# A decoder layer on eight cores: masked scores taken out of the score matmuls, a seventeenth column in the sums over heads, and a new order of calls

**Profile.** One profiled execution on the slowest core, in us unless ns is written; L12 is line 12 of the kernel. 1 busy time (PEld: TensorE's weight loads), 2 busy tenths in 40 slices (PEclk: granted clock), 3 DMA queues, 4 the chain that ended last, 5 costly groups with the idle time before them and its releaser, 6 DMA issues.

```text
span 111.6 us, 2179 instructions; the slowest of 8 cores (110.1 to 111.6 us)
## 1 busy us (share of the span) xinstructions
PE 85.1 (76%) x820; PEld 58.2 (52%) x820; DVE 90.0 (81%) x198; ACT 57.6 (52%) x111; POOL 60.7 (54%) x66
## 2 busy tenths in 40 slices
PE   0419969999998997799999999997568400796760
PEld 0418957667666766376564665753425200466740
DVE  5968297899967999279989898999996959689951
ACT  4001048316885066639987667747771155347530
POOL 5358860005807215763979689892299380794000
PEclk9999999999999999999999999999999955569997
DMA  2898999996000000000000000000000000000011
GB/s 79 231 215 237 270 350 197 290 292 192 22 6 0 0 0 0 0 6 3 3 0 0 6 0 0 6 0 0 0 0 0 0 0 3 6 0 0 0 37 46
DMA packets 2408, 6.95 MB, mean 62 GB/s; under 512 B 268, under 2 KB 492, under 8 KB 2014
## 3 DMA queue, kind: packets, MB, share of 16 engines
q1 hardware_dynamic: 2386, 6.81, 22.1%
q10 hardware_dynamic: 12, 0.02, 0.1%
HBM read 6.59 MB, written 0.23 MB: 61 GB/s over the span
## 4 chain that ended last, share of the span: by engine, by line
PE 50%; DVE 37%; issue 6%; POOL 3%; ACT 2%; POOLq 0%; DVEq 0%
PE scores L1136 9%; PE W L976 5%; PE scores L1130 4%; PE scores L1145 4%; PE scores L1201 3%; DVE negmax L497 3%; DVE den L503 3%; PE HO L1160 2%; PE W L1095 2%; DVE xn L382 2%; DVE raw_w L540 2%; PE scores L1033 2%; DVE b_amax L546 2%; DVE b_sc L511 2%; PE HO L988 2%
## 5 line engine op out<-in xcount | busy, mean ns | idle before, releaser
L278 POOL TENSOR_TENSOR pr<-ex_room,rden 125x896 f32<-125x896 f32 x12 | 20.6, 1745 | 6.6 <-DVE rden L507 4.2
L261 POOL TENSOR_TENSOR w_t<-raw_w,w_inv 128x1024 f32<-128x1024 f32 x6 | 11.6, 1933 | 16.7 <-DVE w_inv L423 14.8
L497 DVE TENSOR_REDUCE negmax<-scores 125x56 bf16<-125x896 f32 x12 | 13.1, 1090 | 4.3 <-PE scores L1136 4.2
L266 POOL TENSOR_TENSOR q_w<-w_r,w_sc 128x1024 bf16<-128x1024 bf16 x6 | 11.4, 1912 | 6.7 <-DVE w_r L429 6.7
L787 ACT ACTIVATE ex_room<-scores 125x896 f32<-125x896 f32 x12 | 11.0, 920 | 6.3 <-PE scores L1145 5.6
L503 DVE TENSOR_REDUCE den<-ex_room 125x56 f32<-125x896 f32 x12 | 12.5, 1069 | 0.4 <-ACT ex_room L787 0.4
L1136 PE MATMUL scores<-qz,kT 64*125 64x224 f32 x96 | 12.3, 375 | 0.0
L1136 PEld LDWEIGHTS scores<-qz,kT 64*125 64x125 f32 x96 | 8.1, 183 | 4.0 <-issue 4.0
L1130 PE MATMUL scores<-bars,identb 125*125 125x448 bf16 x24 | 6.9, 371 | 0.8 <-DVE qz L490 0.8
L1145 PE MATMUL scores<-negmax,identb 125*125 125x448 bf16 x24 | 7.0, 374 | 0.5 <-DVE negmax L497 0.2
L391 DVE TENSOR_REDUCE w_amax<-raw_w 128x128 f32<-128x2048 f32 x3 | 6.8, 2259 | 0.0
(11 more groups left out here) (215 smaller groups left out, 207.6 us busy)
## 6 DMA issues: line engine op xcount, KB each, us to landing
raw_w<-ffn_w SPq DMA_DIRECT2D x3, 1024.0 KB, 14.2
aw<-a_w SPq DMA_DIRECT2D x4, 256.0 KB, 6.4
cw<-c_w SPq DMA_DIRECT2D x4, 256.0 KB, 14.2
ctxT<-ctx_t SPq DMA_DIRECT2D x2, 375.0 KB, 12.8
mask<-mask_t SPq DMA_DIRECT2D x1, 328.1 KB
xs<-x SPq DMA_DIRECT2D x1, 224.0 KB, 3.2
out<-xn SPq DMA_DIRECT2D x2, 112.0 KB, 1.9
w_t<-bias_cols ACTq DMA_DIRECT2D x1, 4.0 KB
```

Of the source, the lines that this page charges most:

```text
L261: pool.tensor_tensor(blocks(w_t[:, i % 2]), blocks(piece(raw_w, i)), spread(piece_blocks(w_inv, i), WC // BLK), ALU.mult).then_inc(s["w_t" ...
L266: pool.tensor_tensor(blocks(piece(q_w, i)), blocks(w_r[:, i % 2]), spread(piece_blocks(w_sc8, i), WC // BLK), ALU.mult).then_inc(s["w_q"], 1)
L278: pool.tensor_tensor(pr[:, kc, :, q].rearrange("p h t -> p t h"), ex[:, i % 4], rden[:, i].unsqueeze(2).to_broadcast([KP, HALF, H]), ALU.m ...
L497: dve.tensor_reduce(negmax[:, i], scores[0:KP, 2 * r:2 * r + 2, 0:8 * HALF].rearrange("p j (t h) -> p t j h", h=8), AX.XY, ALU.max, negate ...
```

**Timings so far.**

| what | value |
|---|---|
| median of 3 runs | 113.12 us (112.87 to 113.28) |
| the profiled execution, its own time | 113.31 us |
| its span, slowest core (core 1) | 111.6 us |
| spans of the eight cores | 110.1 to 111.6 us |
| busy, PE / DVE / ACT / POOL | 85.1 / 90.0 / 57.6 / 60.7 us |
| DVE's share of the span | 81% |
| chain that ended last, by engine | PE 50%, DVE 37% |

**Computes.**

```python
def _L0_xattn_ref(query, key, value, mask, Wq, bq, Wk, bk, Wv, bv, Wo, bo):
    ...
    energy = jnp.einsum('bhqd,bhkd->bhqk', Q, K) / scale
    energy = jnp.where(mask == 0, jnp.asarray(NEG_INF, energy.dtype), energy)
    attention = jax.nn.softmax(energy, axis=1)
    x = jnp.einsum('bhqk,bhkd->bhqd', attention, V)
    x = x.transpose(0, 2, 1, 3).reshape(B, -1, D_MODEL)
    ...
x = x + _L0_attn_ref(_layernorm(x, axis=-1), ...)
x = x + _L0_xattn_ref(_layernorm(x, axis=-1), ctx_1024, ctx_1024, mask_Bx1xSxS2_if1, ...)
x = x + _L0_ffn_ref(_layernorm(x, axis=-1), ...)
```

**Patch.** Masking is done in another way. The bars are gone from `score`, so that its first product starts each bank. The mask tile itself is turned in place into `even`, f32: 1/16 where the mask is zero, else 0. The ring `ex` gets seven slots (`SLOTS`) with a seventeenth column behind the 16 heads; `sinks(n)` on ACT fills that column with `even` times 2^64, for seven steps at once and then for the five that are left. `head_sum` sums 17 columns, so that a masked pair has a huge sum and its weights become zero. The share that a masked pair is to have, 1/16 of the value for each head, comes from `evenly(b)` on PE: the product of `even` with the values, ahead of the batch's `heads`, into the same bank. For it `values(n)` on ACT also writes the values once without gaps (`v_flat`). Some tiles move into the room of others (`a_ex`, `downT`, `x_t` and others).

```diff
-BARRED = -2.0 ** 100
+SLOTS = 7
+OPEN, SINK = 1.0 / H, 2.0 ** 64
...
-        ex = ex_room[0:KP].rearrange("p (i t h) -> p i t h", i=4, h=H)
+        ex = sb("ex", [KP, SLOTS, HALF, H + 1])
...
-        bars = sb("bars", [KP, B, NKC, TOK], BF16)
+        even = mask[:].bitcast(FP32)
...
-                    dve.tensor_scalar(bars[:], mask[:], 0, BARRED, ALU.is_equal, ALU.mult).then_inc(s["masks"], 1)
+                    dve.tensor_scalar(even, mask[:], 0, OPEN, ALU.is_equal, ALU.mult).then_inc(s["masks"], 1)
...
                 def head_sum(i):
                     dve.wait_ge(s["exp"], i + 1)
-                    dve.tensor_reduce(den[:, i], ex[:, i % 4], AX.X, ALU.add).then_inc(s["sum"], 1)
+                    if i % SLOTS == 0:
+                        dve.wait_ge(s["sinks"], i // SLOTS + 1)
+                    dve.tensor_reduce(den[:, i], ex[:, i % SLOTS], AX.X, ALU.add).then_inc(s["sum"], 1)
...
                     act.wait_ge(s["v_ps"], n + 1)
+                    act.copy(v_flat[b][:, chunks[0]:chunks[-1] + 1].rearrange("p c d -> p (c d)"), W1[0:KP, 0:len(chunks) * D])
...
+                def sinks(n):
+
+                    act.wait_ge(s["masks"], 1)
+                    count = min(SLOTS, STEPS - n * SLOTS)
+                    if n:
+                        act.wait_ge(s["sum"], count + (n - 1) * SLOTS)
+                    at = even.rearrange("p b c (u t) -> p (b c u) t", u=2)
+                    act.activation(ex[:, 0:count, :, H], at[:, n * SLOTS:n * SLOTS + count], ACT.Identity, scale=SINK
+                                   ).then_inc(s["sinks"], 1)
+
                 def exp(i):
                     act.wait_ge(s["less"], i + 1)
-                    wait(act, s["prob"], i - 3)
+                    wait(act, s["prob"], i + 1 - SLOTS)
...
-                    for j in range(2):
-                        pe.matmul(scores[0:KP, 2 * r + j, 0:8 * HALF], identb[0:KP, 0:KP],
-                                  bars[:, b, kc, u * HALF:(u + 1) * HALF].unsqueeze(2).to_broadcast([KP, HALF, 8]),
-                                  start=True, stop=False, skip_group_check=True)
...
+                def evenly(b):
+
+                    pe.wait_ge(s["v"], 2 * b + 2)
+                    if b == 0:
+                        pe.wait_ge(s["masks"], 1)
+                    ps = ho.take("oT", b + 1)
+                    for kc in range(NKC):
+                        for m in range(NE):
+                            pe.matmul(ps[:, m * TOK:(m + 1) * TOK], v_flat[b][:, kc, m * P:(m + 1) * P], even[:, b, kc],
+                                      start=(kc == 0 and m == 0), stop=False, skip_group_check=True)
...
                 constants()
+                keep_warm(8, mid)
                 self_inputs()
-                keep_warm(6, w1)
+                keep_warm(8, ho)
```

More of the change, by code:

```diff
@@ L307, in _ @@
                 weight_units(4)
+                weight_units(5)
+                weight_product(3)
                 normalise(0)
@@ L601, in _ @@
                 weight_amax(2)
-                masks()
                 weight_rounded(0)
                 self_outputs(0)
+                weight_clipped(0)
+                masks()
                 self_outputs(1)
-                weight_clipped(0)
                 variance(1, 0)
-                weight_top(1, 2)
                 variance(1, 1)
                 cross_inputs(0)
+                weight_top(1, 2)
+                cross_inputs(1)
                 weight_scales(1, 2)
-                cross_inputs(1)
+                queries()
                 weight_rounded(1)
-                queries()
                 weight_clipped(1)
@@ L617, in _ @@
                 key_max(1)
+                weight_rounded(2)
+                weight_rounded(3)
+                weight_clipped(2)
+                weight_clipped(3)
                 head_sum(0)
-                weight_rounded(2)
-                weight_clipped(2)
                 key_max(2)
@@ L849, in _ @@
                 weight_halves(1)
+                residual(1, 1)
+                keys(2)
                 values(2)
[L851 to L853 removed]
                 inputs(0)
                 weight_copy(0)
+                sinks(0)
                 queries(0)
                 weight_halves(2)
+                weight_halves(3)
                 inputs(1)
+                keys(3)
                 exp(0)
@@ L901, in _ @@
                 gated(3)
+                weight_copy(4)
                 hidden_T(0)
-                hidden_T(1)
-                weight_copy(4)
                 weight_copy(5)
@@ L1263, in _ @@
                 inputs(1)
-                keep_warm(14, ho)
+                key(3)
                 score(0)
@@ L1272, in _ @@
                 less_max(2)
-                carry(0)
+                evenly(0)
                 less_max(3)
+                weight_T(1)
                 score(4)
@@ L1281, in _ @@
                 score(7)
+                carry(0)
                 less_max(6)
+                less_max(7)
                 heads(0, 0)
-                less_max(7)
-                heads(0, 1)
                 score(8)
                 score(9)
+                heads(0, 1)
                 less_max(8)
+                less_max(9)
                 heads(0, 2)
-                weight_T(2)
-                less_max(9)
+                weight_T(3)
                 project(0)
@@ L1294, in _ @@
                 score(11)
+                value(3)
                 less_max(10)
-                weight_T(3)
+                evenly(1)
                 less_max(11)
-                value(3)
+                inputs_T(0)
                 heads(1, 0)
-                inputs_T(0)
                 gate_up(0)
```

129 lines of the change are left out of this document (61 added, 68 removed).

**Estimate beforehand.** Bound: a ring of PE, DVE and ACT to some 72 us, bars on PE, then a serial feed-forward part. The 2.3 us left at the end gave 111.0 profiled, 110.8 from the median; forecast 110.9, range 109.5 to 113.0.

**Effect.** The edit saved 2.9% of the run time.

The changed kernel takes 109.84 us (median of 4 runs, 109.72 to 110.36) against 113.19 (112.87 to 113.28) for the kernel before on the same chip: ratio 0.971 [0.968, 0.975], 3.3 us less. The forecast was 110.9. The profiled execution took 110.36 us, the highest of the four, with a span of 108.6 us on core 5. A program on all eight cores has a second, slower state in some of its executions (`e1_order` took 115.1 us in two of them and 119.4 in two others, where cores showed a clock of 0.82), and all times and ratios here are of the faster one.

A forecast was written before the change was run, and what follows sets the result against it.

The forecast's parts named there:

- the ring: Cross-attention loop of PE, DVE and ACT, up to some 72 us; forecast to gain 1.0 us by step 7, 2.1 by step 9.
- the forecast's own range: Whole kernel: 110.2 to 111.9 us, from other costs of evenly, the sums and normalise.
- the stated one: Whole kernel: 109.5 to 113.0 us, meant to hold 8 in 10, taking in faster early projections and delays at POOL's port.
- the early clock: Rival, early projections: new warming matmuls bring full clock sooner on all cores, another 1.0 to 1.5 us gone, 109.7; chance 0.13.
- Up to the first score, 0.4: Ahead of the cross-attention loop: first scores complete at 46.8 instead of about 47.15, 0.4 us gained.
- `evenly` 1.3, sums +67 ns, flat copies 0.58 and 0.35: Added work: evenly on PE 1.3 us a batch, each DVE sum +67 ns, ACT's gap-free value copies 0.58 and 0.35.
- The port, 0.45 and 0.25 "in the count": DVE's weight_rounded(2) and weight_rounded(4) meet POOL's products on the shared port, costing 0.45 and 0.25 us.
- DVE becomes the bound, with PE 0.7 behind it: Cross-attention loop: a pair of steps costs DVE 4.3 us and PE 3.6, so DVE sets the pace.
- The seven slots cover `normalise(0)` at 58.1: POOL's normalise(0) starts late, near 58.1 us, but no exponential before step 7 waits for it.
- Behind the ring: Feed-forward part: input_units(0) at 73.05, hidden(0) at 80.9, second input_units at 88.3; 2.3 us gained to the end.
- the port and queue: Rival: waits at POOL's port and queue give the gain back, 113.0 to 113.2 us; chance 0.17.
- The falling clock: Rival: PE, less busy in the cross-attention loop, drops to half clock, 115.8 us, or 112 if only in the tail; chance 0.13.

The follow-up runs named there:

- e1_order: Changed kernel's new order of calls without its masking: bars, four slots and 16-column sums as before; ratio 1.0165 to the kernel before.
- e11_halfbars: Changed kernel with one product of zeros, of a bar's size, put on PE ahead of every score; ratio 0.9877 to the kernel before.
- e5_ring4: Changed kernel with exp(i) waiting for normalise(i - 4), as in a ring of four slots; ratio 0.9994 to the kernel before.
- e4_max11: Changed kernel with key_max(11) ahead of input_units(0), as before the change; ratio 0.9772 to the kernel before.
- e2_mask: Kernel before with all of the new masking but the old order of calls; ratio 1.0069 to the kernel before.
- e3_warm: Changed kernel with the starting warming matmuls of before: none ahead of the self inputs, six instead of eight behind; ratio 0.9704 to the kernel before.
- e7_noeven: Changed kernel with both calls of evenly left out, so a masked pair's share is missing; ratio 0.976 to the kernel before.
- e8_front: Changed kernel with key(3) in place of ten warming matmuls, and keys(3) and sinks(0) earlier; ratio 0.9816 to the kernel before.

**Why the prediction held, and where it didn't.**

The direction was right, and so were the two places: less work on PE in the ring, then DVE's order. The size was too small, 2.3 us forecast for 3.35. The measured 109.84 lies outside the forecast's own range (110.2 to 111.9). It lies inside the stated one only because that had been stretched down to 109.5 for the early clock, which did not come about: that much is luck. By its steps:

- **Up to the first score, 0.4.** The first maximum started at 46.80 on the profiled core, just as forecast, but by errors that cancel: the front was worth 0.8 to 1.0 on the other cores, core 5's clock rose 1.7 us sooner than core 1's before, and its context came 1.35 late. This is the mis-sized term that most moves the median. The hand count had the bank W1 free for `value(2)` at 38.7; on core 0, whose clock rose nearly as late as core 1's before, it began at 37.54. A part of that went again: `sinks(0)` took 0.90 for the 0.45 taken.
- **`evenly` 1.3, sums +67 ns, flat copies 0.58 and 0.35.** 1.49 with its tail, about 1.3 to the next start; +59 ns; 0.59 and 0.37. Not forecast: +64 ns for each exponential into slots 17 apart, 0.8 us on ACT, which no wait shows.
- **The port, 0.45 and 0.25 "in the count".** DVE paid neither. `weight_rounded(2)` ran while POOL was idle. `weight_rounded(4)` took 0.42 at 67.56, though a product of POOL ended only at 67.70; why it didn't wait these 0.14 I can't show. POOL's next product, from 67.65, took 1.96 where their median is 1.75, so there POOL was the one that lost 0.2. And `weight_rounded(1)` started as POOL ended and took 0.41 for the 1.12 of the earlier trace rows.

```profile
44.04 0.41 DVE L432 TENSOR_SCALAR w_r<-w_h 128x1024 uint16<-128x1024 uint16 x1
...
48.81 0.75 DVE L432 TENSOR_SCALAR w_r<-w_h 128x1024 uint16<-128x1024 uint16 x2
```

  `weight_clipped(1)` therefore ended at 44.92 and not at 45.4, `weight_halves(3)` started at 47.02 for 47.4, and `exp(2)` at 53.42 for 53.8. This 0.3 to 0.4 stays: steps 5, 7 and 9 end at 60.05, 64.18 and 69.33 for 60.45, 64.5 and 69.6.
- **"DVE becomes the bound, with PE 0.7 behind it."** Wrong as a mechanism, though the numbers of the steps came out. With 0.7 us of room in each pair, one bar per score (0.52 a pair) would have been free; `e11_halfbars` shows 1.8 us for 3.1, and only one pair in which it cost as little as 0.1. The count per pair left out what else PE has between the scores (`weight_T`, `carry`, `project`), and that both engines stand in one loop (score, maximum, `less_max`, exponential, next score), so that work of either can lengthen it. Which of the two weighs more the runs don't separate.
- **The seven slots cover `normalise(0)` at 58.1.** It started at 57.61 and eight ran in 13.65 us. The cover was counted at nothing in time; `e5_ring4` shows that, with the clock's fall that follows the wait, all of the gain hangs on it.
- **Behind the ring.** `input_units(0)` at 72.79 (73.05), `hidden(0)` at 80.61 (80.9), the second `input_units` at 87.74 (88.3): 2.9 earlier than before, not 2.3. From `hidden(0)` to `hidden_scales(0)` another 0.3 came that the forecast didn't have. Its row is the first one of the scales, 0.72 before and 0.25 after: before, it began while POOL was at `weight_units(5)` and ended 0.05 behind that product's end, and the new order has moved the product away.

```profile
85.33 1.93 POOL L261 TENSOR_TENSOR w_t<-raw_w,w_inv 128x1024 f32<-128x1024 f32 x1
86.59 0.72 DVE L511 TENSOR_SCALAR b_sc<-b_amax,g 112x64 f32<-112x64 f32 x1
...
83.74 0.25 DVE L519 TENSOR_SCALAR b_sc<-b_amax,g 112x64 f32<-112x64 f32 x1
```

  `e4_max11` confirms that the last maximum's place is worth 1.0 at `input_units(0)`.

Of the rivals, the port and queue did not decide here. In `e2_mask` the port took 2.2 us of DVE and with it the ring's gain; here it was kept away by where the new order puts the roundings, by the rows. The early clock did not come about (`e3_warm`). The falling clock did not show in after before 87 us, but it did in `e1_order`, `e4_max11`, `e5_ring4`, `e7_noeven` and `e8_front`, so the kernel stands close to it. What it costs can be read in `e7_noeven`: 0.5 us slower than after, where core 5 without the fall was 0.3 faster. The Trainium skill (TensorE: Matmul & The Clock Gate, "The HAM clock gate") ties the throttle to how busy PE has been of late. `e7_noeven` agrees in so far as the clock fell about where PE's wait had grown from 0.8 to 2.8 us; that one core of eight had the same wait and no fall, its rows don't explain.

**What to carry over.**

A change in a loop that goes through three engines is not worth what the busiest of them saves: put the removed work back by halves and see whether the time follows from the first half on. Parts of a change may be worth nothing or less alone (+0.7% and +1.65% here) and 3% together, because each leaves a wait, or lets the clock fall, where only the other helps. After speeding up one engine, look for what its work now meets: an operation beside another engine's long one on a shared port, or a clock that falls on some cores after TensorE has waited. And read several cores: the slowest one of a run can be late by a transfer or by its clock, which the others don't have.

**What the chip showed that I had not expected.**

A constant column written by ACT into slots 17 apart takes 0.90 us for 392 elements a partition, as long as an exponential of 896 in a row took (0.92); for 280 it is 0.68. Two kernels with fewer matmuls were slower than after, and the cores without a fall of the clock show that it was the clock: its mean in a ten-us stretch went to 0.76 (`e7_noeven`) and 0.83 (`e8_front`). And two cores of the same program differ by 1 us in the first maximum (46.10 and 45.08) where their clock first rises at 14.1 and 11.9 us, and carry that difference to the end; seven of the eight cores follow this line, and the eighth is core 5 with its late context.
